# Graph keys, projected graph values and the first two groups of head values issued as one run of narrow products

**Profile.** The page is one execution under the profiler, slowest core; times in us unless marked ns, Lnnn a source line. Parts: engine busy times, 40 slices in busy tenths (PEclk is TensorE's granted clock), DMA queues, the critical chain, the costliest instruction groups (busy, mean ns, idle before and its releaser), DMA issues.

```text
span 432.0 us, 10515 instructions
## 1 busy us (share of the span) xinstructions
PE 416.3 (96%) x3682; PEld 371.1 (86%) x3682; DVE 333.5 (77%) x782; ACT 255.7 (59%) x505; POOL 157.0 (36%) x171
## 2 busy tenths in 40 slices
PE   7989999999999999999999999999999999999985
PEld 7867799879997899879997899879997898678975
DVE  1587468868988788868988788868988768868865
ACT  6347646664937566655937475656837574557433
POOL 5920335042443245043534245043524234035323
PEclk9959999999999999999999999999999999999998
DMA  7791630045001430054001520053000520110000
GB/s 261 252 311 45 177 76 2 3 125 129 27 5 52 128 74 25 2 147 104 24 2 50 137 65 25 2 164 85 24 2 26 164 61 3 28 56 2 24 2 24
DMA packets 19993, 31.46 MB, mean 73 GB/s; under 512 B 2288, under 2 KB 12288, under 8 KB 19712
## 3 DMA queue, kind: packets, MB, share of 16 engines
q1 hardware_dynamic: 19680, 30.60, 24.5%
q10 hardware_dynamic: 288, 0.52, 0.4%
HBM read 16.16 MB, written 2.11 MB: 42 GB/s over the span
## 4 chain that ended last, share of the span: by engine, by line
PE 79%; DVE 9%; DMA 3%; issue 3%; POOL 2%; ACT 2%; SPq 1%; DVEq 0%; ACTq 0%; POOLq 0%
PE bk L1384 15%; PE bk L1530 9%; PE bk L1478 7%; PE bk L1393 7%; PE bk L1561 7%; PE bk L1449 6%; PE bk L1645 5%; DVE mx L943 4%; PE bk L1630 3%; PE bk L1375 3%; PE bk L1637 3%; PE bk L1498 2%; PE bk L1577 2%; PE bk L1415 2%; PE bk L1462 2%
## 5 line engine op out<-in xcount | busy, mean ns | idle before, releaser
L943 DVE TENSOR_REDUCE mx<-bk 128x2 f32<-128x512 f32 x128 | 84.2, 684 | 8.9 <-PE bk L1449 8.4
L1449 PE MATMUL bk<-KS,QS 126*128 126x256 f32 x256 | 54.8, 302 | 2.0 <-DMA KS<-mask_scratch 1.1
L717 ACT ACTIVATE cw_f<-bk 128x512 f32<-128x512 f32 x64 | 36.4, 596 | 28.4 <-PE bk L1478 27.5
L1478 PE MATMUL bk<-QS,KS 128*128 128x256 f32 x256 | 52.0, 300 | 0.2 <-DMA QS<-mxp 0.2
L495 POOL TENSOR_TENSOR adj_i<-adj_i,edge 128x880 f32<-128x880 f32 x7 | 13.4, 1918 | 91.8 <-DVE cnt L969 91.8
L1478 PEld LDWEIGHTS bk<-QS,KS 128*128 128x128 f32 x256 | 37.3, 189 | 9.6 <-issue 5.9
L1449 PEld LDWEIGHTS bk<-KS,QS 126*128 126x128 f32 x256 | 40.1, 197 | 6.0 <-DVE mx L943 2.4
L717 ACT ACTIVATE PT_late<-bk 128x512 f32<-128x512 f32 x64 | 36.3, 596 | 7.3 <-PE bk L1478 6.4
L515 POOL TENSOR_TENSOR s<-s,mx 128x320 f32<-128x320 f32 x28 | 20.6, 735 | 53.1 <-DVE mx L1099 53.1
L1063 DVE COPY OT<-bk 128x256 f32<-128x256 f32 x32 | 13.5, 422 | 23.9 <-PE bk L1561 23.9
L475 POOL TENSOR_TENSOR hT_lo_part<-hT_lo_part_f,cw 128x512 fp32r<-128x512 f32 x14 | 17.7, 1287 | 27.7 <-DVE hT_lo_part L999 27.7
(11 more groups left out here) (250 smaller groups left out, 1172.2 us busy)
## 6 DMA issues: line engine op xcount, KB each, us to landing
QS<-qp SPq DMA_DIRECT2D x23, 256.0 KB, 3.9
KS<-kp SPq DMA_DIRECT2D x23, 256.0 KB, 3.7
adj_i<-in_adj SPq DMA_DIRECT2D x8, 440.0 KB, 3.3
xt<-in_x SPq DMA_DIRECT2D x8, 256.0 KB, 3.1
x<-in_x SPq DMA_DIRECT2D x8, 256.0 KB, 2.6
out<-acc SPq DMA_DIRECT2D x7, 256.0 KB, 2.2
ow_lo_f<-in_ow_w SPq DMA_DIRECT2D x1, 1280.0 KB, 10.6
gw<-in_gat_w SPq DMA_DIRECT2D x1, 1024.0 KB, 6.8
```

The lines of the kernel that those rows point to most:

```text
L717: nc.scalar.activation(PT[n % PT_HEADS].rearrange("p t q -> p (t q)"), ST_BK[n % 2][:], ACT.Exp, scale=SCALE).then_inc(exp_done, 1)
L943: nc.vector.tensor_reduce(mx[:, t, n:n + 2], S_BK[j % 2][:].rearrange("p (h q) -> p h q", h=2), AX_X, ALU.max).then_inc(max_done, 1)
L1449: last = mm(S_BK[j % 2][:, i * L:(i + 1) * L], QS[0:SCORE_K, n + i, t * P:(t + 1) * P], KS[0:SCORE_K, n + i, :], start=True, stop=True)
L1478: last = mm(ST_BK[n % 2][:, t * L:(t + 1) * L], KS[:, n, t * P:(t + 1) * P], QS[:, n, :], start=True, stop=True)
```

**Old kernel.**

| what | before |
|---|---|
| time, median of three | 433.37 us (432.9 to 433.53) |
| profiled execution: its own time / span | 433.77 us / 432.0 us |
| granted TensorE clock, mean | 0.984 |
| TensorE (PE) busy, share of the span | 96% |
| VectorE (DVE) / ScalarE (ACT) busy | 77% / 59% |
| chain that ended last: PE / DVE / ACT | 79% / 9% / 2% |
| key products L1703, value products L1611 | 112 each, 16 a step |
| an ordinary pair of 128x256 products, start to start | 0.24 us |

**Task.**

```python
# transformer block, 16 heads of 16
scores = jnp.einsum('blhd,bmhd->bhlm', q, k) / scale
attn = jax.nn.softmax(scores, axis=-1)
attn_out = jnp.einsum('bhlm,bmhd->blhd', attn, v).reshape(B, L, D)
x = x + attn_out @ wo.T + bo
x = x + gelu(adaln(x) @ w1.T + b1) @ w2.T + b2
# graph attention over the first 20 nodes, once for each direction d
self_feat = vcq @ W_self.T + b_self
kv = self_feat[:, :20]
qh = (self_feat @ Wq.T + bq).reshape(B, N, H, dh)
kh = (kv @ Wk.T + bk).reshape(B, ng, H, dh)
aff = jnp.einsum('bnhd,bmhd->bnhm', qh, kh) * (1.0 / np.sqrt(dh))
w = jax.nn.softmax(jnp.where(mask, aff, NEG) + label_bias[:, :, None, :], axis=-1)
out_t = jnp.einsum('bnhm,bmf->bnhf', w, kv)
out = jnp.einsum('bnhf,hgf->bnhg', out_t, Wout) + bout.reshape(H, F // H)
```

**Patch.** The shifted scores of head 7 go ahead of the key products. The value products follow the keys directly, into columns 256 to 383 of the same bank 5, and both first groups of head values come next, before the graph queries. ScalarE's copy of the key rows waits for the value products and stands after head 6's exponential; VectorE builds `VB` before the first eviction of head values, waiting for that copy; the transpose of the keys waits for `VB`.

```diff
--- before.py
+++ after.py
@@ -688,7 +688,7 @@
                                              bias=col[:, C_BSELF + k:C_BSELF + k + 1]).then_inc(sfT_hi, 1)
 
                 def graph_key_rows():
-                    act.wait_ge(kh_psum, b + 1)
+                    act.wait_ge(vp_psum, b + 1)
                     act.wait_ge(khT_psum, b)
                     nc.scalar.activation(khr[:], bk[5][:, 0:P], ACT.Copy).then_inc(khr_done, 1)
 
@@ -730,7 +730,7 @@
                         nc.scalar.activation(mxp[0:EARLY, 0, 0], bk[7][0:EARLY, 0:L], ACT.Copy).then_inc(one_mx_hi, 1)
                     if a is not None and n == 5:
                         high_maxima(2)
-                    if b is not None and n == 5:
+                    if b is not None and n == 6:
                         graph_key_rows()
                     if h is not None and n == 7:
                         high_parts(0, qp, q_stack, NSLOT, C_BQ)
@@ -1077,11 +1077,11 @@
 
                 def graph_values():
 
-                    dve.wait_ge(vp_psum, b + 1)
+                    dve.wait_ge(khr_done, b + 1)
                     dve.wait_ge(o2_psum, U * b)
                     nc.vector.tensor_tensor(
                         VB[:, :, :, 0:CV].rearrange("p d c (j g) -> p (d c) j g", j=CH),
-                        values_bank[:, 0:P].rearrange("p (e o g) -> p e o g", o=1, g=HD)
+                        bk[5][:, 2 * P:3 * P].rearrange("p (e o g) -> p e o g", o=1, g=HD)
                         .to_broadcast([P, ND2 * NC, CH, HD]),
                         mask4.rearrange("p (o j q) -> p o j q", o=1, q=1).to_broadcast([P, ND2 * NC, CH, HD]),
                         ALU.mult).then_inc(vb_done, 1)
@@ -1111,6 +1111,8 @@
                         rden2[:, u].rearrange("p (c j o) -> p c j o", j=CH, o=1).to_broadcast([P, NC, CH, HD]),
                         ALU.mult).then_inc(o2_done, 1)
 
+                if b is not None:
+                    graph_values()
                 heads_out(0)
                 if a is not None and b is None:
                     weight_parts(5, gsq_f32, gsq)
@@ -1123,7 +1125,6 @@
                     edge_sums()
                 heads_out(1)
                 if b is not None:
-                    graph_values()
                     if a is not None:
                         edge_bias()
                     graph_scores(0)
@@ -1604,11 +1605,9 @@
 
                 def graph_value_rows():
 
-                    if a is not None:
-                        pe.wait_ge(qh_done, ND2 * ND * b + ND)
                     for k in range(ND):
                         for j in range(CH):
-                            last = mm(values_bank[j * KROW:(j + 1) * KROW, 0:P], kvT[:, k],
+                            last = mm(bk[5][j * KROW:(j + 1) * KROW, 2 * P:3 * P], kvT[:, k],
                                       gout[:, k, j * P:(j + 1) * P], start=(k == 0), stop=(k == ND - 1))
                     last.then_inc(vp_psum, 1)
 
@@ -1621,8 +1620,6 @@
                         pe.wait_ge(qh_done, ND2 * ND * b + ND)
                         if h is not None:
                             pe.wait_ge(rest_done, 2 * ND * h + ND)
-                    if u == 1:
-                        pe.wait_ge(vb_done, b + 1)
                     if u == NT:
                         pe.wait_ge(qh_done, ND2 * ND * (b + 1))
                     w = HPT * NONGT
@@ -1692,34 +1689,31 @@
                 next_queries(1, (2,))
                 shifted(6)
                 maxima(2)
+                shifted(7)
                 if b is not None:
                     if isinstance(b, int) and b == 0:
                         pe.wait_ge(w_gat2, 16)
                     pe.wait_ge(kv_done, ND * (b + 1))
-
                     for k in range(ND):
                         for j in range(ND2 * ND):
                             d, c = divmod(j, ND)
                             last = mm(bk[5][j * KROW:(j + 1) * KROW, 0:P], kvT[:, k],
                                       gk[d][:, k, c * P:(c + 1) * P], start=(k == 0), stop=(k == ND - 1))
                     last.then_inc(kh_psum, 1)
-                shifted(7)
+                    graph_value_rows()
                 head_values(0)
+                head_values(1)
                 graph_queries(0, 0)
                 if b is not None:
                     pe.wait_ge(khr_done, b + 1)
+                    pe.wait_ge(vb_done, b + 1)
                     nc.tensor.transpose(bk[5][:, P:2 * P], khr[:], ident).then_inc(khT_psum, 1)
                 graph_queries(0, 1)
-                if b is not None and a is None:
-                    graph_value_rows()
-                head_values(1)
                 if a is not None and b is None:
                     keep_warm(6, bk[5])
                 shifted(8, 9)
                 graph_queries(1, 0)
                 shifted(10, 11)
-                if b is not None and a is not None:
-                    graph_value_rows()
                 shifted(12, 13)
                 if a is None:
                     graph_queries(1, 1)
```

**Predicted.** TensorE was taken to bound the kernel, fed in turn by ScalarE's exponentials. ScalarE would take back the 4.2 us of saved borders: 0.67 us late less 0.48 idle, net 0.19 a step, 1.3 in seven, giving 434.6 us (432.3 to 436.2).

**After the run.** The kernel now needs 0.57% more time.

The changed kernel takes 435.83 us (median of 17 runs, 433.9 to 437.06) against 433.41 us of the kernel before on the same chip: a ratio of 1.0057, 95% interval 1.0048 to 1.0066, or 2.4 us slower. The profiled execution took 435.93 us, its span 434.1 us.

A forecast was written before the change was run, and what follows sets the result against it.

The forecast's parts named there:

- The saved borders: Between narrow and full products on TensorE: about 0.1 us each, six in seven steps worth 4.2 us of TensorE work.
- ScalarE takes the saving back: ScalarE's queue in each graph step: queries' eviction holds head 8's exponential until about 235.1; four exponentials later 0.67 us late.
- The wait of head values 1 for head 7's exponential: Key-row copy, ending near 230.8, precedes that 0.57 us exponential on ScalarE; head values 1 start near 231.4.
- that idle time now vanishes. Net 0.19 us a step: ScalarE ahead of head 12's exponential: 0.48 us idle vanishes against 0.67 us lateness; 1.3 us slower in seven steps.
- The way to the other side: Exponentials' slack after head 12 larger than read, half the saved borders come through: 431.2 us; faster by over 0.2%: 0.22.
- the rival's figure: 431.2 us, from larger slack after head 12 and half the saved borders; faster by over 0.2% had chance 0.22.

**Why the prediction was right in direction and low in size.**

The prediction was 434.6 us, 1.3 us slower than before, in a range of 432.3 to 436.2; the kernel measured 435.83 us, 2.4 us slower (ratio 1.0057, interval 1.0048 to 1.0066).

**The main cause** is the place of the second group of head values (head values 1) ahead of the direction-0 graph queries. ScalarE evicts those queries ahead of head 8's exponential; with the queries later it idles 2.17 us instead of 1.14 before the eviction, exponential 8 starts 0.62 us later in the step, and the scores of head 10, which go into the bank that exponential 8 empties, wait for it. Moved alone in the kernel before, that group made it 2.2 to 2.4 us slower (435.2 against 432.84 us, ratio 1.0050); put back alone in the changed kernel, it took the loss away (432.86 us, ratio 0.9992).

**The saved borders were read rightly.** The prediction put a border between narrow and full products at about 0.1 us and six of them in each step. After the change the value products take 0.44 us behind the keys, where the keys alone among full products took 0.57, and the second group of head values follows the first after 0.86 us, once its wait is gone, where a group alone took 1.00. Over the whole stretch it comes to the 0.6 us that six borders were to give: from the transposes of the last maxima to the first direction-1 queries TensorE took 5.62 us before (228.75 to 234.37), and the value rows, later in the step, another 0.58; with the key copy moved behind head 7's exponential, where TensorE does not wait for ScalarE in that stretch, the same products took 5.58 (228.85 to 234.43) instead of 6.20. The Trainium skill, "TensorEngine Tiling (Array Packing)", section "Key Properties", says that a change of tiling mode drains TensorE; the trace agrees in that each passage from one width to the other costs time, about 0.1 us here.

**That ScalarE takes the saving back** was right, up to exponential 8. Head values 1 were expected 2.65 us after the transposes of the last maxima (231.4 less 228.75) and came after 2.71 (232.10 less 229.39); the eviction was expected after 5.45 and came after 5.55; exponential 8 was to start 0.67 us later in the step and started 0.62 later. The wait of head values 1 for head 7's exponential, with the key copy ahead of it, was foreseen too, and is 1.1 to 1.4 us of the loss: with the copy moved behind that exponential, and the rest of the change kept, the kernel took 434.17 us, 1.33 above the kernel before, ratio 1.0024. The two parts are not to be added: putting head values 1 back lowers the ratio by 0.0065 and moving the key copy by 0.0033, together more than the loss of 0.0057.

**The step that was mis-sized** is "that idle time now vanishes. Net 0.19 us a step". ScalarE had idled 0.48 us ahead of head 12's exponential; the prediction put all of it down to the value rows that kept TensorE busy, and let it absorb so much of the delay of 0.67. Only 0.30 came back: 0.18 us idle remained, exponential 12 starts 0.32 us later and the stretch of the step to the end of head values 3 is 0.36 us longer, times seven 2.5 us. The value rows made just those 0.30 us. In the step read from each trace the idle time is 0.18 us in all three kernels in which they stand ahead of the graph queries and the queries' eviction ahead of exponential 8, and 0.48 and 0.49 in the two that keep them behind the scores of head 11. The other 0.18 us is a wait on the same chain: exponential 12 needs scores 12, which need exponential 10 to empty their bank, so two heads take 1.2 us around that loop (235.67 to 236.86), not twice the 0.57 us of an exponential; from exponential 8 to exponential 12 that made 2.46 us (235.67 to 238.13) instead of 2.28.

The 0.30 us were slack as long as the value rows went: with head values 1 put back in the changed kernel, exponential 8 starts 0.30 us later than before and exponential 12 at the same place in the step (8.42 us). With head values 1 alone moved ahead in the kernel before, nothing was absorbed: exponential 8 starts 0.24 us later, the scores of heads 10 and 11 wait for it, the value rows stand behind them, and exponential 12 starts 0.25 us later.

**The way to the other side** was more slack behind head 12's exponential, so that half the saved borders come through, 431.2 us. There was none: in all six kernels the stretch ends 3.90 to 4.03 us after the start of that exponential. With head values 1 put back, four of the six borders stay saved, and the time is that of the kernel before (ratio 0.9992, interval 0.9977 to 1.0007). The joined run went below it, to 431.24 us, only when ScalarE was given the scores of heads 8 to 11 among the queries and evicted the queries behind them; that this is the rival's figure says nothing for its reason, and no run shows what the new order alone is worth.

The Trainium skill, "TensorEngine Tiling (Array Packing)", section "PSUM Bottleneck", says that tiling speeds up TensorE but not the evacuation of PSUM, which may become the bottleneck. The trace agrees in that TensorE waits more for the engine that empties its banks: the weight loads of the shifted scores stood idle until exponentials ended for 2.7 us in the whole run before (1.5 and 1.2 us), and 13.4 us after. But with the joined run kept and the order of scores and eviction changed it was 2.9 us (1.5 and 1.4), so here the late start of the exponentials made the wait, and not their own time.

What stays open is how the lost 0.62 us at exponential 8 divides between the late scores of head 8 and the eviction queued ahead of it; the kernel with scores among the queries changed both places at once.

**What to carry to other kernels.**

Before moving work ahead of a product, look at who waits for that product: here 1.0 us of head values ran while ScalarE evicted the queries, and moving it forward left ScalarE idle (2.17 us instead of 1.14) and TensorE waiting. A gap in another engine's queue is slack only if what ends it doesn't itself wait on the same chain; with two banks in turn, follow the loop of product, exponential and next product, and count its round (1.2 us here), not the two exponentials alone (1.14). A saving on the busiest engine came through here only once its consumer was fed: with the same joined run, giving the consumer its input first turned a loss of 0.57% into a gain of 0.42%, of which the new order may have made a part by itself.

**What the runs showed that was not expected.**

VectorE's busy time grew by 5.1 us (333.5 to 338.6), though it does the same work. One line accounts for more than all of it: the sum for the edge bias (L981), seven times 0.29 us before and seven times 1.22 us after, or 6.5 us more. The timeline after shows VectorE and GpSimd side by side:

```profile
236.88 1.28 POOL L508 TENSOR_TENSOR x<-x,row 128x512 f32<-128x512 f32 x1
237.04 1.22 DVE L981 SCALAR_TENSOR_TENSOR addb<-vb,edge,cnt 128x80 f32<-128x80 f32 x1
```

Before, it ran clear of that GpSimd instruction:

```profile
235.81 1.28 POOL L508 TENSOR_TENSOR x<-x,row 128x512 f32<-128x512 f32 x1
...
237.29 0.29 DVE L981 SCALAR_TENSOR_TENSOR addb<-vb,edge,cnt 128x80 f32<-128x80 f32 x1
```

With the value operands built early instead of just ahead of the sum, VectorE reaches the sum while GpSimd still adds, and ends 0.10 us after it (238.26 and 238.16); GpSimd's 1.28 us are unchanged. The Trainium skill, "SBUF — State Buffer", section "Who interferes with whom", says that a VectorE instruction with two inputs in SBUF contends with a GpSimd instruction that reads SBUF, and that the order of issue decides who blocks; these rows agree, with GpSimd first by 0.16 us. In this step it cost nothing: VectorE's next instruction waited 0.86 us more for TensorE's graph scores, and the kernel with scores among the queries is the fastest though it has the long sum as well.
